# TensorE's filler flips left out at three places of a cross-attention and expert kernel

**Profile.** The page is one execution under the profiler, slowest core; times in us unless marked ns, Lnnn a source line. Parts: engine busy times, 40 slices in busy tenths (PEclk is TensorE's granted clock), DMA queues, the critical chain, the costliest instruction groups (busy, mean ns, idle before and its releaser), DMA issues.

```text
span 328.3 us, 6614 instructions
## 1 busy us (share of the span) xinstructions
PE 310.8 (95%) x1910; PEld 263.2 (80%) x1910; DVE 284.2 (87%) x621; ACT 241.9 (74%) x877; POOL 226.4 (69%) x350
## 2 busy tenths in 40 slices
PE   6998799989998999999999999999999999889986
PEld 5475678878876898889888888889888888777765
DVE  4898798999889998899889998999889988978773
ACT  3897799858685777678787777677887777667631
POOL 5899959888885788487785788488776776344210
PEclk9999999999999999999999999999999999999997
DMA  7901502201000010001000100001000000000000
GB/s 234 329 3 65 175 3 66 65 16 34 1 2 1 26 41 1 2 17 50 0 0 19 46 3 0 0 16 48 0 0 0 33 2 0 2 1 33 2 0 32
DMA packets 7081, 11.23 MB, mean 34 GB/s; under 512 B 912, under 2 KB 5392, under 8 KB 7056
## 3 DMA queue, kind: packets, MB, share of 16 engines
q1 hardware_dynamic: 6480, 9.62, 9.0%
q0 software_dynamic: 288, 1.05, 1.0%
q10 hardware_dynamic: 288, 0.26, 0.2%
HBM read 9.88 MB, written 1.05 MB: 33 GB/s over the span
## 4 chain that ended last, share of the span: by engine, by line
PE 69%; DVE 10%; ACT 8%; POOL 6%; issue 5%; DMA 1%; SPq 0%; DVEq 0%; POOLq 0%; ACTq 0%
PE ps_tr L1143 7%; PE ps_pT L1143 6%; PE ps_o L1138 4%; PE ps_s L1138 4%; PE ps_s L1140 4%; PE ps_s L1139 4%; PE ps_q L1138 3%; PE ps_o L1140 3%; PE ps_o L1139 3%; PE ps_q L1140 3%; PE ps_q L1139 3%; ACT probs L672 3%; PE ps_pT L1139 3%; PE ps_pT L1140 3%; PE ps_pT L1138 3%
## 5 line engine op out<-in xcount | busy, mean ns | idle before, releaser
L672 ACT ACTIVATE probs<-ps_s,sbias,qscale 128x256 f32<-128x256 f32 x124 | 68.7, 562 | 37.9 <-DVE sbias L898 37.1
L763 DVE TENSOR_TENSOR pT_lo<-ps_pT,pT_hi 128x512 fp32r<-128x512 f32 x64 | 43.7, 683 | 7.1 <-ACT pT_hi L545 7.0
L262 POOL TENSOR_TENSOR qrot<-qprod 128x256 f32<-128x256 f32 x30 | 22.1, 738 | 39.5 <-DVE qprod L794 39.1
L545 ACT ACTIVATE pT_hi<-ps_pT 128x512 fp32r<-128x512 f32 x64 | 38.0, 598 | 6.7 <-PE ps_pT L1143 6.7
L1143 PE MATMUL ps_pT<-ident,probs 128*128 128x128 f32 x256 | 38.5, 274 | 3.2 <-DVE probs L927 2.7
L794 DVE TENSOR_TENSOR qprod<-ps_q,q_tab 128x1024 f32<-128x1024 f32 x32 | 39.1, 1221 | 1.7 <-PE ps_q L1140 0.8
L469 POOL TENSOR_TENSOR probs<-probs,rsums_pool 128x512 f32<-128x512 f32 x31 | 32.8, 1059 | 10.3 <-DVE rsums_pool L1095 10.3
L1138 PE MATMUL ps_s<-kT_lo,qT_hi 128*128 128x256 f32 x128 | 38.8, 303 | 0.4 <-DVE qT_lo L763 0.2
L891 DVE TENSOR_REDUCE ps_o<-ps_s 128x2 f32<-128x512 f32 x60 | 38.7, 688 | 0.5 <-PE ps_s L1140 0.5
L1143 PEld LDWEIGHTS ps_pT<-ident,probs 128*128 128x128 f32 x256 | 30.4, 140 | 10.8 <-DVE probs L927 4.0
L1140 PE MATMUL ps_s<-kT_hi,qT_hi 128*128 128x256 f32 x128 | 36.1, 282 | 0.0
(11 more groups left out here) (232 smaller groups left out, 986.2 us busy)
## 6 DMA issues: line engine op xcount, KB each, us to landing
w_raw<-in_weights SPq DMA_DIRECT2D x9, 512.0 KB, 4.9
x_ln<-in_x SPq DMA_DIRECT2D x8, 128.0 KB, 2.0
w_hi<-in_weights POOLq DMA_DIRECT2D x2, 512.0 KB, 6.4
x_res<-in_x SPq DMA_DIRECT2D x8, 128.0 KB, 2.0
out<-later_tokens SPq DMA_DIRECT2D x8, 128.0 KB, 1.9
ctx_raw<-in_ctxT SPq DMA_DIRECT2D x6, 128.0 KB, 2.1
w_raw<-in_weights SPq DMA_DIRECT2D x2, 256.0 KB, 4.5
ffn_in_w<-in_experts_in SPq DMA_DIRECT2D x1, 136.0 KB, 5.7
```

Of the source, the lines that this page charges most:

```text
L545: return a_.activation(dst, src, ACT.Copy)
L672: ins = a_.activation(probs[:, h, :], ps_s[h // 2][:, (h % 2) * KEYS:(h % 2 + 1) * KEYS], ACT.Exp, bias=sbias[:, h:h + 1], scale=qscale[:, ...
L763: return v_.tensor_tensor(dst, src, hi.bitcast(F32), ALU.subtract)
```

**Starting point.**

- time, median of 3: 328.81 us
- the profiled execution: time, span: 330.07 us, 328.3 us
- busy: TensorE, VectorE, ScalarE, GpSimd: 95%, 87%, 74%, 69%
- chain that ended last: TensorE, VectorE, ScalarE, GpSimd, issue: 69%, 10%, 8%, 6%, 5%
- start of the first scores, after the second filler: 20.27 us
- start of the flip of the last gated activations: 324.12 us
- mean granted clock of TensorE over the span: 0.994
- granted clock 321.5 to 324.1 us, 324.1 to 326 us: 0.50, 0.97

**Reference program.**

```
x = x + xattn(layernorm(x), ctx)          # q, k: RMS norm and rotation; k, v from [ctx, layernorm(x)]
    scores = q @ k.T / sqrt(128); probs = softmax(scores); out = (probs @ v) @ Wo.T
x = x + experts(layernorm(x))
    gate = softmax(x @ router_w.T) * top2_mask
    out  = sum_e gate_e * (silu(x @ down_w[e].T) @ up_w[e])
```

**Change tried.** All three calls of the filler and its function are left out; nothing else is changed.

```
-            def keep_busy(flips, ps):
-                with pe.Fori(0, flips // 4):
-                    for _ in range(4):
-                        flip(ps[:, 0:P], ident[:, :])
...
             pe.wait_ge(s_const, 4)
-            keep_busy(16, ps_tr)
             pe.wait_ge(s_ctx, 16)
             pe.wait_ge(s_wk_half, 16)
             project_whole(ps_kv, ctx_raw, wK, range(1))
...
             q_flip(0, ps_s[1], first_rows)
             k_flip(4, ps_o)
-            keep_busy(24, ps_s[0])
...
                     k_flip(g - s + KV + 2 * (s - 1))
-                if n == TAIL_TO - 1:
-                    keep_busy(12, ps_s[0])
                 if s == 0 and 2 <= b <= B + 1:
                     gated_flip(g)
```

More of the change, by code:

```diff
@@ L1143, in flip @@
                 return t_.matmul(out, src, ident[:, :], is_transpose=True, start=True, stop=True)
[L1145 to L1150, removed]
             def project(ps, l_hi, l_lo, c):
```

**Predicted.** To about 37 us a chain through TensorE once, then VectorE and above all GpSimd; then TensorE is longest; the last 10 us a chain through the last tokens' experts. +1.4 +1.2 -0.5 gives 330.8 us, range 328.8 to 333.0.

**Outcome.** New time over old: 1.0075, so slower.

With all three fillers left out the kernel takes 331.15 us (median of 7 executions, 330.69 to 334.73); the one before takes 329.33 us beside it (7 executions, 328.79 to 329.54). The ratio is 1.0075, with a 95% interval from 1.0048 to 1.0103: slower by about three quarters of a per cent. The profiled execution took 330.69 us, its span is 329.0 us.

The account below looks back on a forecast made before the run.

Parts of the forecast that it names:

- The first filler's end: First key projection: it starts cold without the filler, key products start some 1.4 us later, no slack on GpSimd; +1.4 us.
- The gap left by the second filler: Ahead of the first scores: TensorE idle 2.7 us; a fallen clock costs 2.5 us, given one half, so +1.2 on average.
- Leaving out the third filler: Tail: flip of the gated activations comes 1.0 us sooner, last product at the low level costs 0.4 more; gain 0.5 us.
- the forecasts of 330.8 and 328.2 us: Whole kernel: 330.8 from all three terms; 328.2 if the clock holds, GpSimd waits absorb the cold start, only the tail gains.

**Why the prediction was right in sum, and which step failed.**

The main cause: without filler work TensorE computes at the lower of its two clock levels (1.2 GHz) at places where the chain of waits runs through it, and the first two fillers had taken next to nothing from that chain. (In one of four profiles the chain runs through the first filler: TensorE went from it to the first projection at 5.97 us without a pause.) Two places make up most of the loss. The first is the projection of the first keys: with the first filler alone left out the kernel took 330.34 us where the one before, run beside it, took 329.51, a ratio of 1.0031 (1.0016 to 1.0045). The second is the gap ahead of the first scores, 2.75 us without TensorE work once the second filler is gone: with the first filler kept and the other two left out it took 330.51 us, a ratio of 1.0037 (1.0018 to 1.0055), and from the kernel without the third filler only (329.43 us) that one differs by the second filler alone. The two kernels part the change between them, and their losses of 0.31% and 0.37% add to 0.68%, against the 0.75% of the whole change (331.15 us beside 329.33). The shares are less certain than the sum: the other parting, the second filler alone (0.12%, 0.9994 to 1.0031) and the first and third (0.58%, 331.47 us beside 329.54), adds to 0.70% but gives the gap less. The gap acts in a part of the executions only: with all three left out, in a second set of seven, four took 330.85 to 331.32 us, and the profiled one of these lost only in the cold start and in the tail; three took 333.49 to 333.87.

- *The first filler's end was to cost 1.4 us, as the first key projection starts cold and the chain behind has no slack.* Right in mechanism and direction; the projection lost what was forecast, the kernel somewhat less. In four profiles with that filler the first key products start at 8.61 to 9.31 us, in four without it at 9.80 to 10.52: 1.07 us on average. From the first pass of the projection to the products it is 2.80 us with the filler and 4.25 without it, 1.45 us more, but that pass started 0.38 us sooner in the four without it. The distance from the products to the flip of the second slot's queries is 28.6 us with and without the filler in six of the eight profiles. The kernel's median rose by 0.83 us; beside those executions of the kernel before in which the clock did not fall in the tail (by their mean clock, 329.10 us) it is 1.24. That the weights landed later is ruled out: in the changed kernel's profile they came 0.77 us sooner, and the products began 1.01 us later all the same. The part that is slow already varies more than the estimate, made from a single profile, could show: there the first two passes took 1.33 us, and behind the same filler they took 1.10 to 2.04 us in four profiles.
- *The gap left by the second filler was to let the clock fall in half the executions and cost 2.5 us then.* Right in mechanism and in how often: with that filler alone left out, five of ten executions were 0.96 us or more above the other five. How often differs from kernel to kernel, five of fourteen with all three left out. The size was too large for the kernel without the second filler: in its profile the granted clock fell only at the eighth of the twelve score passes and rose again near 25 us, and 1.4 us reached the chain. With all three left out the step between the two groups of executions is 2.4 us (medians 333.56 and 331.13). That the upper three lost it in the gap fits their mean clock (0.98 against 0.992), but none was profiled, so why the step is larger there stays open.
- *Leaving out the third filler was to gain 0.5 us, since it holds up the flip of the gated activations.* This step failed. (Its own terms, 1.0 less 0.4, make 0.6, and the forecasts of 330.8 and 328.2 us go by 0.6.) It rested on one profiled execution of the kernel before, in which the clock had fallen ahead of that filler, so that its 12 flips took 2.77 us. With the first filler alone left out the clock stayed up, they took 1.47 us, were over before the activations were ready, and the last product took 0.67 us; with the second filler alone left out the same. From the copy of the seventh sequence's flipped activations to the start of the last sum on VectorE it is 6.56 and 6.57 us then, 7.58 in the profile of before, and 7.04 to 7.24 in five profiles without the filler, where the last product takes 1.15 to 1.19 us. So the filler costs 0.3 to 0.5 us in one kind of execution and saves 0.5 to 0.7 in the other. Of 30 executions of the kernel before, 11 had a mean clock of 0.994 or 0.995 like the profiled one (median 329.66 us) and 19 of 0.998 or more (329.10). The kernel without the third filler took 329.43 us, between the two and beside 329.51 for all 30: no gain. The price of the low level was also put too small, at 0.4 us: the last product took 0.52 us longer (1.19 and 0.67), and its flip 0.12 to 0.15 where it was slow too (0.45 against 0.33 and 0.30).

The sum came out right, +2.0 forecast and +1.8 measured, partly by luck: the first two terms came out smaller than forecast, and the gain of the third, which should have made up for it, was not there. The split between the two losses could be told only by leaving out single fillers: that the first was the whole loss, a theory formed from the two profiles, fell when the kernel with that filler kept was still 1 us slow.

The Trainium skill, "TensorE: Matmul & The Clock Gate", section "What's actually happening", says that the array's default state is the throttled one and that activity releases it. The first filler agrees with that: all its 16 flips took 0.23 us each, the 24 of the second 0.116. The same section says that the point of the transition varies from run to run of one kernel; the first two passes of the first projection, 1.10 to 2.04 us in four profiles whose kernels are alike up to there, agree.

**What to carry to other kernels.**

Work that nobody reads can pay where it fills a wait of TensorE ahead of a chain that goes through it, and it costs nothing as long as it ends before what TensorE waits for. Whether it does should be read from more than one execution: the filler in the tail was 1 us in the way in one profile and not at all in another. Leave fillers out one by one, and look at the single times with their clocks and not at the median alone, as a clock that falls in part of the executions shows as two groups.

**What the runs showed of the hardware that was not expected.**

- The granted clock reads 1.00 from the start of the span, while the first filler's flips took 0.23 us each and those of the second 0.116. Ahead of the first record of a change the level has to be read from durations.
- After 2.75 us without any TensorE work the clock fell in one profile, and only 1.1 us into the work that followed (near 21.8 us, granted clock 0.50 until about 25); after the same 2.75 us it stayed up in three others (all three left out, twice, and second and third left out).
- In the tail the clock can fall at different places in like kernels: near 320.8 us in the profile of before, and only behind the last product with the first or the second filler alone left out. Without the third filler it fell before the last product or within 0.1 us of its start in all five profiles.
- The landing of the first weights moved by 0.77 us between profiles (3.68 and 4.45 us behind the start of the transfer), about as much as each of the effects studied: between the two first profiles the projection took 1.77 us longer (4.19 and 2.42), and the products still began only 1.01 us later.
